# An attention and FFN layer on eight cores, written anew with resident activations and interleaved attention

### What does this kernel compute?

```python
x = x + attn(_layernorm(x), w_qkv, b_qkv, w_out, b_out)
x = x + ffn(_layernorm(x), w1, b1, w2, b2)

# attn
qkv = x @ w_qkv + b_qkv                       # q, k, v to 16 heads
attn = jnp.einsum('bhqd,bhkd->bhqk', q, k) * scale
attn = jnp.where(causal[None, None], attn, -jnp.inf)
attn = jax.nn.softmax(attn, axis=-1)
out = jnp.einsum('bhqk,bhkd->bhqd', attn, v)
return out.transpose(0, 2, 1, 3).reshape(B, T, C) @ w_out + b_out

# ffn
def absmean_quant(w):
    scale = jnp.mean(jnp.abs(w))
    mask = (jnp.abs(w) >= scale * 0.7).astype(w.dtype)
    return jnp.sign(w) * mask
h = jnp.einsum('bsd,fd->bsf', x, absmean_quant(w1)) + b1
h = jax.nn.gelu(h, approximate=False)
return jnp.einsum('bsf,df->bsd', h, absmean_quant(w2)) + b2
```

### Which lines change?

The kernel is written anew, with the same split of the work over core pairs, now by single 128-token blocks. LayerNorm1's output is transposed on TensorE and stays in SBUF. The V projection comes first. Then each head takes 96 steps, each one Q/K matmul of 512 columns, and the attention of the head before is placed between these steps by fixed tables: 20 chunks of at most 512 columns, the values product 4 chunks after the scores. The bound on the scores is computed per head by squares and a matmul with ones; the denominator is a running sum of P on VectorE, then a matmul with ones over its high and low bf16 parts. Masks are applied to the diagonal blocks on GpSimd. The output projection writes its result transposed, with LayerNorm2 amid it, and the FFN holds all 64 hidden tiles in SBUF. Each 1 MB tile of w1 and w2 is read twice: once for the sum of |w| on ScalarE (36 tiles while V is projected, 48 in the heads, 6 in the output projection, 38 in the first FFN half, which are w2's), and once right before its use, when ScalarE makes a sign and VectorE a comparison and a minimum. QKV and output weights are cast to bf16 by their loading DMA. All weights arrive in tile order, one contiguous row per partition, and y leaves transposed.

```diff
+OWN = [[15, 12, 11, 8, 7, 4, 3, 0], [14, 13, 10, 9, 6, 5, 2, 1]]
...
+CHUNK = []
+for _l in (7, 6):
+    for _k in (_l, 8 + _l):
+        CHUNK.append((1, [(_k, (_l - 3) * 128)]))
+for _l in (5, 4):
+    CHUNK.append((1, [(_l, (_l - 3) * 128), (8 + _l, (_l - 3) * 128)]))
+for _l in (7, 6, 5, 4, 3, 2):
+    for _k in (_l, 8 + _l):
+        CHUNK.append((0, [(_k, min(_l + 1, 4) * 128)]))
+for _l in (1, 0):
+    CHUNK.append((0, [(_l, (_l + 1) * 128), (8 + _l, (_l + 1) * 128)]))
+NCH = len(CHUNK)
+NG = NCH * H
+CB = 6
...
+PER = 96
+OFF = 28
+STEP = 4.8
+AVLAG = 4
+B_END = PER * H + OFF + int(STEP * (NCH + AVLAG)) + 1
+S_AT = {PER * (h + 1) + OFF + int(STEP * c): h * NCH + c for h in range(H) for c in range(NCH)}
+V_AT = {PER * (h + 1) + OFF + int(STEP * (c + AVLAG)): h * NCH + c for h in range(H) for c in range(NCH)}
+assert len(S_AT) == NG
+BND_REL = [24, 50, 60, 74, 92, 104]
...
+            def w_sum(k):
+                n = STI[("s", k)]
+                s.wait_ge(sem[f"st{n % 3}"], st_v(n))
+                s.activation(out=stg(n), in_=stg(n), func=AF.Abs, accum_out=pacc[:, k:k + 1]
+                             ).then_inc(sem["sm"], 1)
...
+            def v_chain(n):
+                tt, g = VORD[n]
+                t.wait_ge(sem["tev"], 2 * tt + 2)
+                if n >= 6:
+                    t.wait_ge(sem["vev"], n - 5)
                 for dc in range(16):
+                    if dc % 4 == 0:
+                        t.wait_ge(sem[f"wv{g % 2}{dc // 4}"], 16 * (g // 2 + 1))
+                    inst = t.matmul(bank(n % 6), xt(dc)[:, tt * 128:(tt + 1) * 128],
+                                    wvb(g)[:, dc * 512:(dc + 1) * 512], start=(dc == 0), stop=(dc == 15))
+                inst.then_inc(sem["vmm"], 1)
...
+            def qk_matmul(m):
+                qc, dc = divmod(m, 16)
+                h, k = divmod(qc, 6)
+                if dc == 0:
+                    if k == 0:
+                        t.wait_ge(sem[f"wq{h % 2}"], 32 * (h // 2 + 1))
+                    if qc < 2:
+                        t.wait_ge(sem["vev"], 61 + qc)
+                    else:
+                        t.wait_ge(sem["qev"], qc - 1)
+                w = wkb(h) if k < 4 else wqb(h)
+                c0 = k * 512 if k < 4 else (k - 4) * 512
+                inst = t.matmul(bank(qc % 2), w[:, dc * 128:(dc + 1) * 128], xt(dc)[:, c0:c0 + 512],
+                                start=(dc == 0), stop=(dc == 15))
+                if dc == 15:
+                    inst.then_inc(sem["qmm"], 1)
...
+            def scores(g):
+                h, c = divmod(g, NCH)
+                part, segs = CHUNK[c]
+                if c == 0:
+                    t.wait_ge(sem["qev"], 6 * (h + 1))
+                if g >= 3:
+                    t.wait_ge(sem["ex"], g - 2)
+                else:
+                    t.wait_ge(sem["vev"], 64)
+                o = 0
+                for key, n in segs:
+                    inst = t.matmul(bank(2 + g % 3)[:, o:o + n], kT(h)[:, key * 128:(key + 1) * 128],
+                                    qT(h)[:, part * 512:part * 512 + n], start=True, stop=True)
+                    o += n
                 inst.then_inc(sem["sc"], 1)
...
+            def values(g):
+                h, c = divmod(g, NCH)
+                part, segs = CHUNK[c]
+                if MASKN[c]:
+                    t.wait_ge(sem["mk"], mk_done(g))
+                else:
+                    t.wait_ge(sem["ex"], g + 1)
+                if c in (0, CB) and h >= 1:
+                    t.wait_ge(sem["ao"], 2 * (h - 1) + (1 if c == 0 else 2))
+                o = 0
+                for e, (key, n) in enumerate(segs):
+                    inst = t.matmul(bank(5 if part == 1 else 6)[:, 0:n], vtile(h, key), Pb(g)[:, o:o + n],
+                                    start=(c in (0, CB)), stop=(c in (CB - 1, NCH - 1) and e == len(segs) - 1))
+                    o += n
                 inst.then_inc(sem["av"], 1)
...
+            for m in range(B_END + 60):
+                if m in S_AT:
+                    scores(S_AT[m])
+                if m in V_AT:
+                    values(V_AT[m])
+                if m in BND_AT:
+                    bound(BND_AT[m])
+                if m in DEN_AT and m < PER * (H + 1):
+                    denom(DEN_AT[m])
+                if m < PER * H:
+                    qk_matmul(m)
+                elif PER * H + 8 <= m < PER * H + 22:
+                    op_matmul(0, m - PER * H - 8)
+                elif m >= PER * H + 30 and (m - PER * H - 30) % 7 == 0 and (m - PER * H - 30) // 7 < 14:
+                    op_matmul(1, (m - PER * H - 30) // 7)
+            op_matmul(0, 14)
...
+            def p_exp(g):
+                h, c = divmod(g, NCH)
+                n = sum(w for _, w in CHUNK[c][1])
+                s.wait_ge(sem["sc"], g + 1)
+                if c == 0:
+                    s.wait_ge(sem["ngb"], h + 1)
+                if g >= NP:
+                    s.wait_ge(sem["av"], g - NP + 1)
+                    s.wait_ge(sem["ac"], add_done(g - NP))
+                s.activation(out=Pb(g)[:, 0:n], in_=bank(2 + g % 3)[:, 0:n], func=AF.Exp,
+                             bias=negb(h)).then_inc(sem["ex"], 1)
...
+            def den_inv(d):
+                s.wait_ge(sem["dnm"], d + 1)
+                if d >= 2:
+                    s.wait_ge(sem["ao"], d - 1)
+                s.activation(out=rec(d), in_=bank(7), func=AF.Ln).then_inc(sem["dln"], 1)
+                s.wait_ge(sem["dln"], d + 1)
+                s.activation(out=rec(d), in_=rec(d), func=AF.Exp, scale=-1.0).then_inc(sem["rcd"], 1)
...
+            def sign(k):
+                n = STI[("w", k)]
+                s.wait_ge(sem[f"st{n % 3}"], st_v(n))
+                if k >= 1:
+                    s.wait_ge(sem["qf"], k)
+                if k in (0, 64):
+                    s.wait_ge(sem["thrv"], NTHR * (k // 64 + 1))
+                s.activation(out=sgn, in_=stg(n), func=AF.Sign, scale=SGN_S,
+                             bias=TB[1 if k < 64 else 2]).then_inc(sem["sgn"], 1)
...
+            def quant(k):
+                n = STI[("w", k)]
+                v.wait_ge(sem[f"st{n % 3}"], st_v(n))
+                if 4 <= k < 8:
+                    for i in range(4 * (k - 4) // 2, 4 * (k - 4) // 2 + 2):
+                        v.wait_ge(sem["nrm"], i + 1)
+                elif k in (2, 3):
+                    v.wait_ge(sem["opm"], 16 + k - 1)
+                elif 8 <= k < 68:
+                    v.wait_ge(sem["f1m"], FIDX[(k - 8 if k < 12 else k - 4, 1)] + 1)
+                elif k >= 68:
+                    v.wait_ge(sem["f2m"], k - 67)
+                for q in range(2):
+                    inst = v.tensor_scalar(out=w1qh(k, q), in0=stg(n)[:, q * 1024:(q + 1) * 1024], scalar1=TC[1 if k < 64 else 2],
+                                           scalar2=None, op0=ALU.is_ge)
+                    inst.then_inc(sem["qm"], 1)
+                v.wait_ge(sem["sgn"], k + 1)
+                for q in range(2):
+                    v.wait_ge(sem["qm"], 2 * k + q + 1)
+                    inst = v.tensor_tensor(out=w1qh(k, q), in0=w1qh(k, q), in1=sgn[:, q * 1024:(q + 1) * 1024],
+                                           op=ALU.min)
+                inst.then_inc(sem["qf"], 1)
...
+            def f2(j, q, th, last):
+                t.wait_ge(sem["qf"], 64 + 4 * j + q + 1)
+                for c in range(16):
+                    for tt in th:
+                        if j == 0:
+                            t.wait_ge(sem["gel"], FIDX[(16 * q + c, tt)] + 1)
+                        inst = t.matmul(bank(2 * (j % 4) + tt), w1q(64 + 4 * j + q, c), hg(16 * q + c, tt),
+                                        start=(q == 0 and c == 0), stop=(q == 3 and c == 15))
+                if last:
+                    inst.then_inc(sem["f2m"], 1)
...
+            for b in range(64):
+                if b % 4 == 3:
+                    y_evict(b // 4, 0)
+                    y_evict(b // 4, 1)
+                if b < 60:
+                    quant(68 + b)
...
+    w1r = w1.reshape(64, 128, 16, 128).transpose(0, 3, 2, 1).reshape(64, 128, 2048)
+    w2r = w2.reshape(16, 128, 4, 16, 128).transpose(0, 2, 4, 3, 1).reshape(64, 128, 2048)
+    w12 = c32(np.concatenate([w1r, w2r], axis=0))
```

More of the change, by code:

```diff
@@ L52 @@
 SPL_C = 12582912.0
+BELOW = float(_f(1.0 - 2.0 ** -24))
+SGN_S = 2.0 ** 30
+THR_A, THR_B, NTHR = 9, 32, 35
 ULP_PUSH = float(_f(2.0 ** -24 * 1.001))
[L56 to L69, removed]
-    return out
+OWN = [[15, 12, 11, 8, 7, 4, 3, 0], [14, 13, 10, 9, 6, 5, 2, 1]]
@@ new lines @@
+G1LAG = 6
+VAFTER = [([(i - G1LAG, 1)] if i >= G1LAG else []) + [(i, 0)] for i in range(NT)]
+VREST = [(i, 1) for i in range(NT - G1LAG, NT)] + [(i, 2) for i in range(NT)] + [(i, 3) for i in range(NT)]
+VORD = [c for cs in VAFTER for c in cs] + VREST
+VIDX = {c: n for n, c in enumerate(VORD)}
+CHUNK = []
[7 more added lines that the diff above has]
+        CHUNK.append((0, [(_k, min(_l + 1, 4) * 128)]))
```

(261 more changed lines are left out.)

1239 lines of the change are left out of this document (507 added, 732 removed).

### Where does the old version spend its time?

How to read it: one execution, slowest core, us unless ns; L and a number is a source line. 1 busy time by engine, 2 the same in 40 slices (tenths; PEclk the granted TensorE clock), 3 DMA queues, 4 the chain that set the end, 5 groups by cost and what they waited for, 6 DMA issues and landing times.

```text
span 3688.2 us, 29247 instructions; the slowest of 8 cores (3649.5 to 3688.2 us)
## 1 busy us (share of the span) xinstructions
PE 1897.4 (51%) x10294; PEld 983.8 (27%) x10418; DVE 1073.2 (29%) x1714; ACT 777.8 (21%) x1020; POOL 188.0 (5%) x329
## 2 busy tenths in 40 slices
PE   0013445666899422212212211443029999999999
PEld 0001112222677012212212210111014444444444
DVE  4500000000232555555555550444301112211122
ACT  3424555555000412212212200000230100011000
POOL 0000000000000001111111111111000000000000
PEclk9996677888999556656656655776559999999999
DMA  4497887788311345565565579665632425344352
GB/s 127 165 214 250 258 268 256 253 265 261 122 51 37 111 142 167 176 214 169 171 216 168 189 228 227 173 169 151 168 74 46 90 48 92 65 73 80 57 92 92
DMA packets 513313, 569.33 MB, mean 154 GB/s; under 512 B 353296, under 2 KB 410640, under 8 KB 508944
## 3 DMA queue, kind: packets, MB, share of 16 engines
q1 hardware_dynamic: 389072, 433.13, 42.6%
q0 software_dynamic: 30016, 75.58, 6.5%
q10 hardware_dynamic: 94080, 58.73, 6.2%
HBM read 387.00 MB, written 104.86 MB: 133 GB/s over the span
## 4 chain that ended last, share of the span: by engine, by line
PE 43%; DMA 26%; DVE 11%; ACT 7%; issue 6%; ACTq 5%; SPq 3%; DVEq 0%; POOL 0%; POOLq 0%
DMA p1buf<-w 18%; PE psA L862 12%; PE psB L875 6%; PE psA L875 6%; PE psA L752 3%; PE psB L752 3%; PE psA L732 3%; DVE evq L238 3%; ACTq L668 2%; DMA w2q_hbm<-evq 2%; DVE evq L235 2%; DMA C<-wqkv 2%; ACT p1buf L615 2%; DMA w1q_hbm<-evq 2%; PE psA L838 2%
## 5 line engine op out<-in xcount | busy, mean ns | idle before, releaser
L862 PE MATMUL psA<-C,B 128*128 128x512 bf16 x2008 | 453.0, 386 | 189.1 <-DMA C<-x2ln_hbm 167.7
L732 PE MATMUL psA<-A,C 128*128 128x512 bf16 x753 | 200.3, 431 | 553.3 <-DVE C L424 313.0
L816 PE MATMUL psA<-B,C 128*128 128x129 bf16 x640 | 103.3, 245 | 623.3 <-DVE C L525 623.3
L615 ACT ACTIVATE p1buf<-p1buf 128x1024 f32<-128x1024 f32 x256 | 270.0, 1055 | 381.4 <-DMA p1buf<-w 307.9
L862 PEld LDWEIGHTS psA<-C,B 128*128 128x128 bf16 x2048 | 202.7, 99 | 439.4 <-issue 206.6
L579 DVE TENSOR_TENSOR A<-psB,A 128x512 f32<-128x512 f32 x128 | 79.5, 683 | 666.0 <-PE psB L875 552.1
L732 PEld LDWEIGHTS psA<-A,C 128*128 128x128 bf16 x768 | 82.0, 108 | 671.1 <-issue 603.3
L713 ACT ACTIVATE C<-psA,b1cols 128x512 bf16<-128x512 f32 x128 | 81.0, 684 | 791.1 <-PE psA L862 791.1
L816 PEld LDWEIGHTS psA<-B,C 128*128 128x128 bf16 x640 | 70.2, 110 | 640.7 <-issue 639.0
L424 DVE CAST C<-C 128x4096 bf16<-128x4096 f32 x16 | 36.7, 2294 | 680.9 <-DMA C<-wqkv 680.9
L875 PE MATMUL psB<-B,C 128*128 128x512 bf16 x1002 | 224.6, 379 | 14.0 <-ACT C L713 12.8
(11 more groups left out here) (141 smaller groups left out, 2049.9 us busy)
## 6 DMA issues: line engine op xcount, KB each, us to landing
p1buf<-w SPq DMA_DIRECT2D x512, 512.0 KB, 5.7
C<-wqkv SPq DMA_DIRECT2D x96, 512.0 KB, 7.7
w1q_hbm<-evq POOLq DMA_DIRECT2D x80, 256.0 KB, 5.0
w2q_hbm<-evq POOLq DMA_DIRECT2D x80, 256.0 KB, 5.5
C<-xg SPq DMA_DIRECT2D x16, 1024.0 KB, 7.4
w1q_hbm<-C POOLq DMA_DIRECT2D x48, 256.0 KB, 5.6
w2q_hbm<-C POOLq DMA_DIRECT2D x48, 256.0 KB, 5.4
xln_hbm<-C ACTq DMA_DIRECT2D x16, 512.0 KB, 7.3
```

The source lines that it names most:

```text
L615: s.activation(out=p1s[u % 3], in_=p1s[u % 3], func=AF.Abs, accum_out=pacc[:, lu:lu + 1]).then_inc(sem["p1red"], 1)
L732: inst = t.matmul(ps[:, t4 * 512:(t4 + 1) * 512], lhs, xlnv(dc)[:, t4 * 512:(t4 + 1) * 512], start=(dc == 0), stop=(dc == 15))
L816: inst = t.matmul(pav[:, 1536:1665], PTv[gch % 2][:, u * 256 + qt * 128:u * 256 + qt * 128 + 128], vslot(h, s_), start=(c0 + u == 0), stop ...
L862: inst = t.matmul(psA[:, bank * 512:(bank + 1) * 512], lhs, x2lnfm(dc)[:, t2 * 512:(t2 + 1) * 512], start=(dc == 0), stop=(dc == 15))
```

### How fast was the old version?

| | |
|---|---|
| time, median of 3 runs | 3726.0 us (3682.78 to 3785.05) |
| profiled execution, span of the slowest core | 3688.2 us |
| spans of the cores | 3649.5 to 3688.2 us |
| mean granted TensorE clock | 0.787 to 0.792 |
| DVE, ACT, POOL busy | 29%, 21%, 5% |
| DRAM read, written | 387.00 MB, 104.86 MB |

### What happened to the run time?

Faster: a run takes 48.1% less time than it did.

The kernel after took 1910.7 us (median of four executions) against 3742.5 us before, a ratio of 0.519 (95% interval 0.517 to 0.520). It is faster, and the range of the prediction, 1840 to 2130 us, held the time.

What follows compares the result with a forecast made beforehand. TensorE's work was taken as the bound: 7904 matmuls x 0.22 = 1739 us, plus 25 transposes, 50 start and LayerNorm1, 25 last head and end, stalls of 30, 20 and 50: 1939 us; predicted 1950 us, range 1840 to 2130.

Steps and rivals of the forecast that it cites:

- the sum: Whole kernel: 7904 matmuls of 512 columns at 0.22 us, 1739 us, plus transposes, start, end and stalls, 1939 us.
- denser work would keep the clock: TensorE: matmuls costed at clock 0.98; if engines leave gaps, it may fall towards 0.61, adding 100 to 200 us.
- ScalarE and VectorE stay below TensorE in the heads: Heads: ScalarE, the nearest rival, needs some 25 us per head against 31 us of TensorE.
- 30 us put down for stalls in the heads: Heads: 30 us added to the matmul time for stalls.
- 50 us of stalls in the first FFN half: First FFN half: two 1 MB tiles every 6.9 us need about 290 GB/s, at most 268 seen; 50 us added.
- 20 us of stalls in the output projection: Output projection: 20 us added to the matmul time for stalls.
- 25 for the last head's attention and the end: Last head's attention and the kernel's end: 25 us added to the matmul time.
- quantising a tile costs VectorE 3.2 us: FFN, per 1 MB tile: 2 x 0.75 us comparison and 4 x 0.42 minimum, 3.2 us, under 6.9.

### Why was the prediction right, and where its terms were off?

**The main cause.** The kernel before made TensorE wait while the FFN weights were read, summed and quantised ahead of use. With loads and VectorE's passes of the quantising left out of it, its span fell from 3688 to 2906 us; with the |w| sums and their loads left out, to 3356 us; with both left out, to 2572 us. So 1116 of the 1779 us between the spans of the two kernels (3688 and 1909 us; 63%) lie there. The first of these edits also takes out the quantising's loads: in attention 358 us of the gain was VectorE's work and 185 its waits for loads. What the larger packets and the new order of the weights are worth was not tried apart. In the new kernel the same sums are spread over all stages and cost at most 29 us (1910.7 to 1881.5 us when they are left out), and the quantising stands at its use in the FFN, where VectorE is busy 160 of 400 us in the first half and TensorE all 400. With passes of the old quantising kind put as bare work into the new kernel's heads, 24.7 us per head, VectorE filled up to 95% and the kernel took 2145.1 us, 234 us more.

**The other 663 us** are the difference of stage times in two traces, the old kernel with both parts left out and the new one; no run separates them further, so what follows on their causes is read from the table and not shown by an experiment of its own:

| stage | old, both left out | new |
|---|---|---|
| start and LayerNorm1 to the first V or Q/K matmul | 256 us | in the next line |
| V projection | 266 us | 288 us, with the start |
| Q/K projection | 336 us | in the next line |
| bounds 125, attention 272, reload of its output 109 | 506 us | 522 us, with Q/K |
| output projection, LayerNorm2, reload | 265 us | 185 us |
| FFN | 942 us | 914 us |

The 256 us before the first matmul of a projection, in which LayerNorm1's output went to DRAM and came back transposed, now overlap with V; the 506 us went beside the Q/K projection. Spreading attention finely is part of it, and that was tried: with the 20 chunks of a head placed at every Q/K step instead of every 4.8, TensorE waited 57 us for masks and 13 for Exp, the heads' clock fell from 1.00 to 0.92, and the time rose by 99 us to 2010 us.

**Right: the sum.** 7904 matmuls of 512 columns at 0.22 us were forecast as 1739 us of 1939. They ran at 0.216 us in the FFN (441 us for 2045 recorded in the second half) and, by columns, at 0.219 in the heads, at a granted clock of 1.00. The 0.22 itself was a rounding of 382/1713 = 0.223, from a trace that lacks some matmul records; that it was rounded down brought it nearer to the measured value by luck. The forecast that denser work would keep the clock was right outside the start and the stretch from 880 to 1052 us: the mean clock rose from 0.79 to 0.97.

**Right: ScalarE and VectorE stay below TensorE in the heads.** ScalarE was put at 25 us per head against 31 of TensorE. Busy 357 of 510 us, it took 23 of 32.4 us, and VectorE 22. The 30 us put down for stalls in the heads answer to 33.9 us of waits of the bound's matmul for ScalarE's squares.

**Wrong: 50 us of stalls in the first FFN half.** The forecast took 268 GB/s, the most seen before, as a ceiling, and the need of about 290 as too much. The need was even larger: a tile is 1.05 MB and not 1.0, so two in 6.9 us are 304 GB/s. The core drew 303 GB/s for 200 us (the others 295 to 304), just what was needed, and from 1060 to 1460 us TensorE was never idle. The half took 468 us against 442 of bare matmuls; the 26 us lie at its start, in a wait of 13.8 us for LayerNorm2's sum of the second half of the tokens and in a granted clock below 1.00, and not in transfers. So the rate of the kernel before was no limit of the transfers; what paced it, perhaps its three buffers of half the size or its smaller packets, was not tried. The Trainium skill, "DMA: Bandwidth & Descriptors", Specifications, puts a core's share of the HBM at about 358 GB/s; the trace agrees so far as it goes, with 326 GB/s in its busiest 20 us (from 280 and from 1060 us on).

**Wrong: 20 us of stalls in the output projection.** 512 matmuls are 110 us at full clock; from the first of them to the first FFN matmul it took 185 us, where the forecast had 45 us above the bare matmuls (20 for stalls, 25 for the last head's attention and the end). What was mis-sized is LayerNorm2 on VectorE: TensorE waited 14 us for its running sums and 8.3 for the threshold there, and VectorE was busy 56 of 60 us from 940 us on. The clock of 0.81 in that stretch is not what set it: core 1, whose clock was 1.00 in its dense windows (940 to 980 us), took 185 us too, with a wait of 10.4 us for VectorE before its first FFN matmul.

The errors partly cancel. By stages, forecast against measured: start and V 300 and 288 us, heads and output projection 687 and 707, FFN 951 and 914. So the sum, 1939 us, came within 2% of the span, 1909 us, and some of that is luck.

**Wrong in the plan, unused in the sum: quantising a tile costs VectorE 3.2 us.** It was 2 x 0.76 + 2 x 0.69 = 2.9 us, since a 1024-column minimum in bf16 took 0.69 us and not twice the 0.42 us of a 512-column one.

### What carries over to other kernels?

When one engine's busy time is half of the span, sum its waits by releaser, and ask what stands ahead of the releaser in its in-order queue: the masks that TensorE waited 623 us for took 0.42 us each. Work that must be done once but anywhere (here the sums of |w|) costs 332 us in one stage and at most 29 us when spread over all. Work must go to a stage in which its engine has room: 24.7 us more per head on VectorE, about 70% busy there, cost 234 us. Fill a dense engine's gaps evenly rather than in bursts: with attention in bursts the heads lost 48 us to waits and 66 us to the granted clock that fell after them. And forecast a transfer rate from what paced it, not from the highest rate seen.

### What did the runs show of the hardware that was not expected?

In the profiled execution of the kernel after, six of the eight cores had a granted clock of 0.81, neither of the two levels, from 892 us to 1052 us, whenever they were not at the lower one. Two stretches of 4 us show the end of it on the slowest core, core 4 (us, busy and instructions of TensorE, of its weight loads, of VectorE, ScalarE and GpSimd, then granted clock, DMA share, GB/s):

```profile
1048.00:1052.00 4.00, 4.00 (x17) 1.64 (x16) 0.00 (x0) 0.60 (x1) 0.00 (x0) 0.81 0.68 231
...
1056.00:1060.00 4.00, 4.00 (x21) 1.80 (x19) 2.62 (x4) 3.02 (x3) 0.00 (x0) 1.00 0.76 268
```

TensorE's work did not change there. Cores 2 to 7 entered the state within the same 4 us (888 to 892), just after their clock had risen from the lower level, and left it within the same 4 us (1052 to 1056), though they stood at slightly different places of the program. Cores 0 and 1 had the same load and never entered it. One stretch on core 0 and on core 4:

```profile
core 0: us, PE busy (x) PEld busy (x) DVE busy (x) ACT busy (x) POOL busy (x), PEclk, DMA share, GB/s
944.00:976.00 32.00, 31.84 (x147) 14.51 (x149) 30.79 (x38) 8.79 (x10) 14.06 (x18) 1.00 0.65 227
...
core 4: us, PE busy (x) PEld busy (x) DVE busy (x) ACT busy (x) POOL busy (x), PEclk, DMA share, GB/s
944.00:976.00 32.00, 32.00 (x124) 13.26 (x122) 30.34 (x40) 12.09 (x13) 11.86 (x16) 0.81 0.61 213
```

The matmuls bear the clock out: 0.217 us each on core 0, 0.258 on core 4, and over the 60 us from 940 us on core 4 took 0.263 us each, against 0.216 at full clock. Cores 0 and 1 ended first, at 1896 and 1901 us, the others at 1902 to 1909. The profiled execution without the |w| sums shows no such stretch on any core.

By that rule the 7904 matmuls would have taken, as an estimate from the slower stretch, 7904 x 0.263 = 2079 us. What sets it here was not tried and stays open.
